# Turning normalized x in a two-layer attention kernel: four TensorE transposes, or a block move through DRAM with a VectorE transpose

### What does this kernel compute?

```python
# layer 0: H = 16 heads of 16
xn = layer_norm(x, norm_w, norm_b)
q = (xn @ q_w + q_b).reshape(Bx, Tx, H, -1)
k = (xn @ k_w + k_b).reshape(Bx, Tx, H, -1)
att = jnp.einsum('bnhl,bmhl->bnmh', q, k)
att = att + (1.0 - mask) * -1000000.0
att = jax.nn.softmax(att, axis=2)
v = ((xn @ v_w + v_b) * src_mask[:, :, None]).reshape(Bx, Tx, H, -1)
y = jnp.einsum('bnmh,bmhl->bnhl', att, v).reshape(Bx, Tx, Dx)
scale, shift = jnp.split((jax.nn.silu(emb) @ emb_w + emb_b)[:, None, :], 2, axis=2)
h = layer_norm(y, sb_norm_w, sb_norm_b) * (1.0 + scale) + shift
x = x + jax.nn.silu(h) @ out_w + out_b
# layer 1: the same frame around linear attention:
# q softmaxed over a head's 16, k over the rows; y = q @ (k^T v)
```

### What was edited?

From the seventh batch on (n >= 6) TensorE no longer turns normalized x. GpSimd writes it into a tile `xs` in an order of blocks of 32 columns, one turn earlier than before. One transfer stores `xs` in DRAM, and four transfers load it back so that blocks of 32 rows change places with blocks of 32 columns (`xB`). VectorE then turns each 32 x 32 block (`xF`). ScalarE rounds the high part from `xF` instead of PSUM, and the low part is now subtracted by GpSimd, at the head of its turn, instead of VectorE. The load of x and its statistics are one turn earlier too. The first six batches are worked as before.

```diff
@@ -40,6 +40,9 @@
 EARLY = 2
 
 RAMP = (2, 3)
+
+
+BY_BLOCK = 6
 
 
 def ok(n):
@@ -82,6 +85,7 @@
 def bass_cond_seq_kernel(nc, x, cond, mask_f, mask_i, weights, emb, cols, rows, ident_d, diag_d, fill, out):
     md = nc.dram_tensor("mask_parts", (B, 2, T), F32, kind="Internal").ap()
     nd = nc.dram_tensor("key_mask", (B, T), F32, kind="Internal").ap()
+    xd = nc.dram_tensor("x_normed", (B, 128, 2 * D), F32, kind="Internal").ap()
     yd = nc.dram_tensor("y_normed", (B, 128, 2, D), F32, kind="Internal").ap()
 
     with ExitStack() as ctx:
@@ -169,6 +173,8 @@
             irow = sb("irow", [B, T], I32, scope=first)
             mp = sb("mp", [B, 2, T], scope=first)
         own = [sb(f"u{i}", [128, 2, T]) for i in range(13)]
+        xs = sb("xs", [128, 4, 2, 2, 32])
+        xB, xF = (sb(n, [128, 2, T]) for n in ("xB", "xF"))
         W = [[w[:, n, :, :] for n in range(3)] + [Wo[l][:, :, :]] for l, w in enumerate((W0, W1))]
 
         units = [u[:, :, :] for u in own + later + last]
@@ -207,6 +213,7 @@
         s_x = [sem(f"s_x{i}") for i in range(2)]
         s_st, s_rs, s_xn, s_xtr, s_xT, s_xl = (sem(f"s_{n}") for n in ("st", "rs", "xn", "xtr", "xT", "xl"))
         s_w0, s_w1 = sem("s_w0"), sem("s_w1")
+        s_xd, s_xb, s_xf = sem("s_xd"), sem("s_xb"), sem("s_xf")
         s_lw = [sem(f"s_lw{i}") for i in range(3)]
         s_qm, s_qf, s_hi, s_lo = (sem(f"s_{n}") for n in ("qm", "qf", "hi", "lo"))
         s_in = [[sem(f"s_{c}in{i}") for i in range(RING)] for c in "qk"]
@@ -305,6 +312,20 @@
                 sp.wait_ge(s_lo, 2 * n + w + 1)
                 sp.dma_start(dst[1 + w:128:4, :, :], qp[w][:, 1, :, :]).then_inc(b, 16)
 
+            def xstore(n):
+                sp.wait_ge(s_xn, n + 1)
+                sp.dma_start(xd[n], xs[:, :, :, :, :].rearrange("p a i k c -> p (a i k c)")).then_inc(s_xd, 16)
+
+            def xblocks(n):
+
+                sp.wait_ge(s_xd, 16 * (n - BY_BLOCK + 1))
+                if n > BY_BLOCK:
+                    sp.wait_ge(s_xf, n - BY_BLOCK)
+                by_block = xd[n].rearrange("(b s) (a e) -> a s b e", s=32, a=4)
+                tile = xB[:, :, :].rearrange("p k t -> p (k t)").rearrange("p (b e) -> p b e", b=4)
+                for q in range(4):
+                    sp.dma_start(tile[32 * q:32 * q + 32, :, :], by_block[q]).then_inc(s_xb, 16)
+
             def c_in(n):
                 sp.wait_ge(s_cs, n + 1)
                 sp.dma_start(Qs[n % RING][SHIFTS, :, :], ct[:, :]).then_inc(s_cin[n % 2], 16)
@@ -346,11 +367,16 @@
                     sp.dma_start(out[n].rearrange("(k p) d -> p k d", p=128), x1[n % 7]).then_inc(e_out[n % 7], 16)
 
             for t in range(TURNS):
-                if ok(t + 2):
+                if ok(t + 2) and t < BY_BLOCK:
                     sp.wait_ge(s_xn, t + 1)
                     xload(t + 2)
+                if ok(t + 3) and t >= BY_BLOCK - 1:
+                    sp.wait_ge(s_xn, t + 2)
+                    xload(t + 3)
                 if ok(t - 5):
                     ystore(t - 5)
+                if ok(t + 2) and t + 2 >= BY_BLOCK:
+                    xstore(t + 2)
                 if t < RING:
                     sp.wait_ge(p_fill, 32 * t + 32)
                 if ok(t):
@@ -359,6 +385,8 @@
                     c_in(t - 2)
                 if ok(t):
                     parts(t, 1)
+                if ok(t + 2) and t + 2 >= BY_BLOCK:
+                    xblocks(t + 2)
                 if t + 1 < RING:
                     filled(t + 1)
                 if t == 0:
@@ -399,12 +427,24 @@
                 if n == 1:
                     return
                 g.wait_ge(s_rs, 3 * n + 3)
-                if n >= 1:
+                if n > BY_BLOCK:
+                    g.wait_ge(s_xd, 16 * (n - BY_BLOCK))
+                elif 1 <= n < BY_BLOCK:
                     g.wait_ge(s_xtr, n)
                 for k in range(2):
-                    ins = g.tensor_scalar(xn[:, k, :], xt[n % 2][:, k, :], nm[:, k:k + 1], rs[:, k:k + 1],
-                                          ALU.add, ALU.mult)
+                    if n < BY_BLOCK:
+                        ins = g.tensor_scalar(xn[:, k, :], xt[n % 2][:, k, :], nm[:, k:k + 1], rs[:, k:k + 1],
+                                              ALU.add, ALU.mult)
+                    else:
+                        ins = g.tensor_scalar(xs[:, :, :, k, :].rearrange("p a i c -> p i a c"),
+                                              xt[n % 2][:, k, :].rearrange("p (i a c) -> p i a c", i=2, a=4),
+                                              nm[:, k:k + 1], rs[:, k:k + 1], ALU.add, ALU.mult)
                 ins.then_inc(s_xn, 1)
+
+            def xlow(n):
+                g.wait_ge(s_xT, n + 1)
+                g.wait_ge(s_vm, n)
+                g.tensor_tensor(xT2[:, :, :].bitcast(F32R), xF[:, :, :], xT[:, :, :], ALU.subtract).then_inc(s_xl, 1)
 
             def ynorm(n):
                 g.wait_ge(s_yd, 8 * n + 8)
@@ -538,17 +578,23 @@
                     rs_(t - 3, 1, e_yn)
 
             for t in range(B):
+                if t >= BY_BLOCK:
+                    xlow(t)
                 if ok(t - 5):
                     ynorm(t - 5)
                 if ok(t - 2):
                     csplit(t - 2)
                 if ok(t - 1):
                     vmask(t - 1)
-                if ok(t + 1):
+                if t + 1 < BY_BLOCK:
                     xnorm(t + 1)
+                elif ok(t + 2):
+                    xnorm(t + 2)
                 if ok(t):
                     split(t, 0)
                     split(t, 1)
+                if t + 2 == BY_BLOCK:
+                    xnorm(t + 2)
             ynorm(B - 5)
             csplit(B - 2)
             vmask(B - 1)
@@ -618,11 +664,15 @@
                     exponents(n, g)
 
             def xturned(n):
-                a.wait_ge(s_xtr, n + 1)
+                if n < BY_BLOCK:
+                    a.wait_ge(s_xtr, n + 1)
+                    src = psX[:, :].rearrange("p (k t) -> p k t", k=2)
+                else:
+                    a.wait_ge(s_xf, n - BY_BLOCK + 1)
+                    src = xF[:, :, :]
                 if n >= 1:
                     a.wait_ge(s_vm, n)
-                a.activation(xT[:, :, :].bitcast(F32R), psX[:, :].rearrange("p (k t) -> p k t", k=2),
-                             ACT.Identity).then_inc(s_xT, 1)
+                a.activation(xT[:, :, :].bitcast(F32R), src, ACT.Identity).then_inc(s_xT, 1)
 
             def qk(n, w):
                 a.wait_ge(s_qm, 2 * n + w + 1)
@@ -668,7 +718,7 @@
                 if n >= 1:
                     a.wait_ge(e_tr, n)
                 else:
-                    a.wait_ge(s_xtr, B)
+                    a.wait_ge(s_xtr, BY_BLOCK)
                 for i in range(2):
                     ins = a.activation(xn[:, i, :], x1[n % 7][:, i, :], ACT.Identity, bias=nm[:, i:i + 1],
                                        scale=rs[:, i:i + 1])
@@ -1038,6 +1088,15 @@
                 v.tensor_tensor(xT2[:, :, :].bitcast(F32R), psX[:, :].rearrange("p (k t) -> p k t", k=2),
                                 xT[:, :, :], ALU.subtract).then_inc(s_xl, 1)
 
+            def xturn(n):
+
+                v.wait_ge(s_xb, 64 * (n - BY_BLOCK + 1))
+                if n > BY_BLOCK:
+                    v.wait_ge(s_xl, n)
+                v.transpose(xF[:, :, :].rearrange("p i t -> p (i t)").rearrange("p (q b s) -> p b q s", q=4, b=4),
+                            xB[:, :, :].rearrange("p k t -> p (k t)").rearrange("p (b q c) -> p b q c", b=4, q=4))\
+                    .then_inc(s_xf, 1)
+
             def vbias(n):
 
                 v.wait_ge(s_vm, n + 1)
@@ -1286,13 +1345,15 @@
                 if t in RAMP:
                     xlow(t)
                 maxima(t, 1)
-                if ok(t) and t not in RAMP:
+                if t < BY_BLOCK and t not in RAMP:
                     xlow(t)
                 if t == 0:
                     first_turn()
                 maxima(t, 2)
-                if t >= 1 and ok(t + 1):
+                if 1 <= t < BY_BLOCK - 1:
                     stats(t + 1, 0)
+                elif t >= BY_BLOCK - 1 and ok(t + 2):
+                    stats(t + 2, 0)
                 if ok(t - 5):
                     ystats(t - 5, 1)
                 if t == 1:
@@ -1301,9 +1362,13 @@
                 if t >= 4:
                     for_later(t - 4)
                 maxima(t, 4)
-                if t >= 1 and ok(t + 1):
+                if 1 <= t < BY_BLOCK - 1:
                     stats(t + 1, 1)
+                elif t >= BY_BLOCK - 1 and ok(t + 2):
+                    stats(t + 2, 1)
                 maxima(t, 5)
+                if t + 1 >= BY_BLOCK and ok(t + 1):
+                    xturn(t + 1)
                 maxima(t, 6)
                 if ok(t - 4):
                     divide(t - 4, 0)
@@ -1588,6 +1656,8 @@
             def qk(n, w):
                 if w == 0:
                     pe.wait_ge(s_xl, n + 1)
```

(4 more changed lines are left out.)

### Where does the old version spend its time?

One profiled execution on the slowest core, in us unless ns is written; L12 is line 12 of the kernel. 1 busy time (PEld: TensorE's weight loads), 2 busy tenths in 40 slices (PEclk: granted clock), 3 DMA queues, 4 the chain that ended last, 5 costly groups with the idle time before them and its releaser, 6 DMA issues.

```text
span 893.8 us, 23762 instructions
## 1 busy us (share of the span) xinstructions
PE 864.7 (97%) x8432; PEld 718.7 (80%) x8432; DVE 764.4 (86%) x1577; ACT 669.6 (75%) x1200; POOL 616.8 (69%) x1095
## 2 busy tenths in 40 slices
PE   5899999999999999999999899999999999999996
PEld 5677777777777777778776568999999999999996
DVE  5789999999999999999998667788888888888876
ACT  2257777777777767777777867888888888888875
POOL 3456575656666675757574268888888888888875
PEclk9999999999999999999999999999999999999999
DMA  7862535343443434443424303122222222222101
GB/s 250 266 196 102 185 115 176 123 166 133 153 145 138 159 138 150 143 154 131 167 106 157 122 32 127 46 85 86 86 87 85 89 88 88 86 83 86 38 31 59
DMA packets 77412, 108.54 MB, mean 121 GB/s; under 512 B 7088, under 2 KB 43408, under 8 KB 77168
## 3 DMA queue, kind: packets, MB, share of 16 engines
q1 hardware_dynamic: 77296, 107.03, 35.8%
HBM read 35.60 MB, written 16.88 MB: 59 GB/s over the span
## 4 chain that ended last, share of the span: by engine, by line
PE 89%; DVE 3%; issue 2%; POOL 2%; ACT 1%; DMA 1%; SPq 1%; DVEq 0%; POOLq 0%; ACTq 0%
PE psX L1426 15%; PE psY L1547 13%; PE psM L1426 10%; PE psT L1426 10%; PE psT L1526 6%; PE psT L1505 6%; PE psY L1426 5%; PE psY L1572 3%; PE psT L1437 3%; PE psM L1526 3%; PE psT L1716 3%; PE psY L1666 3%; PE psM L1437 3%; PE psM L1505 3%; PE psX L1584 2%
## 5 line engine op out<-in xcount | busy, mean ns | idle before, releaser
L1032 DVE TENSOR_REDUCE sb_cm<-psT 128x4 f32<-128x1024 f32 x168 | 202.6, 1216 | 12.5 <-PE psT L1526 12.3
L613 ACT ACTIVATE sb_P<-psT 128x1024 f32<-128x1024 f32 x176 | 177.6, 1025 | 27.8 <-PE psT L1505 13.4
L1547 PE MATMUL psY<-sb_P,sb_Vp 128*17 128x256 f32 x2048 | 129.4, 381 | 1.5 <-DVE sb_yr L1058 1.2
L1032 DVE TENSOR_REDUCE sb_cm<-psM 128x4 f32<-128x1024 f32 x88 | 107.1, 1217 | 7.5 <-PE psM L1526 7.4
L1426 PE MATMUL psX<-sb_xT,sb_W0h 128*128 128x256 f32 x488 | 93.7, 294 | 0.7 <-ACT sb_qp L632 0.7
L414 POOL TENSOR_SCALAR sb_ve<-sb_mv 128x2 f32<-128x2 f32 x32 | 7.3, 229 | 124.2 <-DVE sb_mv L1066 124.0
L613 ACT ACTIVATE sb_P<-psM 128x1024 f32<-128x1024 f32 x80 | 81.9, 1024 | 12.9 <-PE psM L1505 6.8
L1547 PEld LDWEIGHTS psY<-sb_P,sb_Vp 128*17 128x17 f32 x2048 | 50.1, 97 | 47.4 <-issue 4.7
L431 POOL TENSOR_TENSOR sb_qp<-sb_qp 128x512 fp32r<-128x512 f32 x64 | 82.0, 1281 | 5.3
L1526 PE MATMUL psT<-sb_Ks,sb_Qs 64*128 64x256 f32 x672 | 74.6, 304 | 2.6 <-DVE sb_cm L1032 1.6
L1426 PEld LDWEIGHTS psX<-sb_xT,sb_W0h 128*128 128x128 f32 x488 | 71.5, 192 | 5.4 <-ACT sb_qp L632 1.2
(11 more groups left out here) (206 smaller groups left out, 2587.1 us busy)
## 6 DMA issues: line engine op xcount, KB each, us to landing
sb_Qs<-sb_qp SPq DMA_DIRECT2D x96, 256.0 KB
sb_Ks<-sb_qp SPq DMA_DIRECT2D x96, 256.0 KB
sb_xt<-in_x SPq DMA_DIRECT2D x32, 256.0 KB, 3.1
y_normed<-sb_Yn SPq DMA_DIRECT2D x32, 256.0 KB, 2.0
sb_u<-in_x SPq DMA_DIRECT2D x32, 256.0 KB, 2.9
sb_u<-y_normed SPq DMA_DIRECT2D x32, 256.0 KB, 3.1
out<-sb_v SPq DMA_DIRECT2D x31, 256.0 KB, 2.2
sb_v<-key_mask SPq DMA_DIRECT2D x32, 128.0 KB, 3.5
```

The lines of the kernel that those rows point to most:

```text
L613: a.activation(P[G % 4][:, :], pairs[place["S", n, g][0]][:, :], ACT.Exp).then_inc(s_ex, 1)
L1032: v.tensor_reduce(cm[n % 2][:, 4 * j:4 * j + 4], scores, AX.X, ALU.max, negate=True).then_inc(s_mx, 1)
L1547: ins = pe.matmul(psY[32 * j:32 * j + 17, y0:y0 + T], Vp[n % RING][:, m, 4 * gr + j, :], Pj[:, c0:c0 + 256], start=(m == 0), stop=(m == 1))
```

### What were the times without the change?

| | us |
|---|---|
| median of 3 runs (lowest to highest) | 897.96 (896.14 to 899.01) |
| span of the profiled execution | 893.8 |
| TensorE matmul busy | 864.7 (97%) |
| TensorE weight load busy | 718.7 (80%) |
| VectorE busy | 764.4 (86%) |
| ScalarE busy | 669.6 (75%) |
| GpSimd busy | 616.8 (69%) |

### Faster or slower?

The kernel now needs 0.98% more time.

The changed kernel takes 905.62 us (median of 4 runs, 903.19 to 908.24) against 897.71 us before (4 runs). The ratio is 1.0098, with a 95% interval of 1.0073 to 1.0123: slower by 1%. The profiled execution has a span of 903.6 us against 893.8.

What follows compares the result with a forecast made beforehand. The prediction took TensorE as the bound in the first layer, VectorE right behind. 26 batches x 0.4 us kept gave 10.4 us, less about 1 us where the two ways meet: 888.5 us, from 880 to 899.

Steps and rivals of the forecast that it cites:

- about 1 us where the two ways of working meet: At the passage from TensorE transposes to the block move: a loss of about 1 us, taken off the 10.4 us gain.
- The steady gain: In each of 26 batches using the new way: 0.4 us kept of TensorE's 0.59 us, 10.4 us in all.
- 0.59 us of its own work: The four transposes ahead of the value matmuls: TensorE loses 0.59 us a batch, 15.3 us in all.
- a reduction 1.85 us later: After the transposes: TensorE already waited 0.42 us for VectorE's row-maximum reduction, and that wait grows when it arrives earlier.
- the 0.6 to 1.2 us estimated: VectorE's new transpose of 128x512 elements takes 0.6 to 1.2 us, replacing a 0.68 us subtraction.
- the 0.15 predicted: At the q product: low part ready at about 305.35 us, product beginning near 305.5, a margin of 0.15 us.
- The strongest way to the other side: Block transpose over 1.5 us, GpSimd's normalize slower, q product waiting: 0.3 us lost a batch, 906 us; slower's chance 0.15.

### Why was the prediction wrong?

I forecast 888.5 us, faster; it came out at 905.6 us, slower, outside the range of 880 to 899 us.

**The main cause is a stall at the handover**, the turns in which the kernel passes from TensorE's transposes to the block move. The prediction allowed "about 1 us where the two ways of working meet" and looked at steady turns only; this term of its sum failed. The kernel lost 12.9 us there in two turns. SyncE issues its transfers in the order of the program, and in the fifth turn a store of blocks that GpSimd finishes last (78.82 us) stood ahead of transfers needed sooner; the load of x for the eighth batch came at 87.87 us, and VectorE idled 10.6 us for it. With both put right in SyncE's order, and nothing else changed, the kernel took 892.4 us, 13.2 us less (12.5 us when each is taken against its own runs of the kernel before), and was faster than the kernel before (0.9958, interval 0.9943 to 0.9973). The handover then cost 0.7 us, so the 1 us would have been right for a kernel in that order. With the load alone put right it took 900.3 us, so the store that stood in the way cost time of its own.

**The clock made the stall longer.** In the kernel after, the granted clock was 1.00 until 85 us, 0.50 (the 1.2 GHz level) from 86 to 99 us and 1.00 (2.4 GHz) from 100 us on; with the handover mended it was 1.00 all through 80 to 100 us. It fell ahead of the longest wait: TensorE had been busy 0.83 of 2 us while it waited for held-up transfers, and its 7.0 us of idle time, for a reduction, began at 86.2 us. It rose at 99 us, after TensorE had been at work again from 93.2 us on, busy 2.29 of 3 us at 93 to 96 us and all of the next 3. Busy time of PE, PEld, DVE, ACT, POOL, clock and DMA share:

```profile
82.00:84.00 2.00, 0.83 (x12) 0.30 (x4) 0.00 (x0) 0.24 (x1) 0.00 (x0) 1.00 0.70 239
...
86.00:88.00 2.00, 0.16 (x4) 0.00 (x0) 0.00 (x0) 1.69 (x3) 0.00 (x0) 0.50 0.84 282
```

The Trainium skill, "TensorE: Matmul & The Clock Gate", Part 1, gives an idle or cold TensorE 1.2 GHz and a busy one 2.4. The trace agrees with these two levels. Four score matmuls took 0.80 us at 93.17 us and 0.51 us at 99.40. From the k product to the next scores it was 99.40 - 95.73 = 3.67 us, against 309.19 - 307.14 = 2.05 us in a steady turn, so about 1.6 us of the 12.9 us were the clock's. The clock dipped once more where the layers meet (0.67 at 524 to 527 us), where this trace falls another 1.4 us behind that of the kernel before; with the handover mended the clock stayed at 1.00 there and the drift was 0.3 us, but no run tried this by itself. Handover, steady turns and this drift come to 12.9 - 4.4 + 1.4 = 9.9 us, close to the 9.8 us between the two profiled spans.

**The steady gain was mis-sized: 0.17 us a batch instead of 0.4.** That TensorE loses 0.59 us of its own work was right. The prediction expected part of it to be lost to a reduction 1.85 us later, where it read that TensorE already waited 0.42 us. That was misread: the 0.42 us is idle time of the weight load; the value products ran on until 303.34 + 1.92 = 305.26 us, and TensorE was busy 100 of 100 us. The largest loss stands right at the value products instead. The kernel before, a steady turn:

```profile
300.83 0.65 PE L1426 MATMUL psX<-sb_W0h,sb_xT 128*128 128x256 f32 x4
...
302.40 0.42 DVE L1058 TENSOR_TENSOR sb_yr<-psY,sb_rd 128x256 f32<-128x256 f32 x1
...
303.88 1.22 DVE L1032 TENSOR_REDUCE sb_cm<-psT 128x4 f32<-128x1024 f32 x1
...
305.42 0.30 PEld L1526 LDWEIGHTS psT<-sb_Ks,sb_Qs 64*128 64x128 f32 x4
...
306.09 0.51 PE L1426 MATMUL psX<-sb_xT,sb_W0h 128*128 128x256 f32 x2
```

The kernel after, the same stretch:

```profile
311.24 0.65 PE L1494 MATMUL psX<-sb_W0h,sb_xT 128*128 128x256 f32 x4
...
311.92 0.69 DVE L1107 TENSOR_TENSOR sb_vb<-psX,sb_rb 128x512 f32<-128x512 f32 x1
...
312.81 0.42 DVE L1117 TENSOR_TENSOR sb_yr<-psY,sb_rd 128x256 f32<-128x256 f32 x1
...
313.38 1.92 PE L1615 MATMUL psY<-sb_P,sb_Vp 128*17 128x256 f32 x32 [0.16 <-DVE sb_yr L1117]
...
314.28 1.22 DVE L1082 TENSOR_REDUCE sb_cm<-psT 128x4 f32<-128x1024 f32 x1
...
315.23 0.30 PEld L1573 LDWEIGHTS psM<-sb_Qs,sb_Ks 64*128 64x128 f32 x4 [0.42 <-issue]
...
315.55 0.30 PEld L1594 LDWEIGHTS psT<-sb_Ks,sb_Qs 64*128 64x128 f32 x4
...
316.22 0.51 PE L1494 MATMUL psX<-sb_xT,sb_W0h 128*128 128x256 f32 x2
```

The end of the v product releases VectorE's addition of the bias, the reciprocal and the division stand behind it in VectorE's order, and the division releases the value products. In the kernel before, the division ended at 302.82 us, 0.07 us after the transposes had begun, so they hid the wait for it. From the last v group to the value products it was 303.34 - 300.83 = 2.51 us before, and is 313.38 - 311.24 = 2.14 us after: 0.37 of 0.59 us shows, and 0.22 us is now spent on the division and its release.

Of the 0.20 us between 0.37 and 0.17, VectorE's block transpose takes 0.11, with its waits: left out, a turn took 14.90 us instead of 15.01. The last 0.09 us stands behind the value products. From their start to the q product it was 306.09 - 303.34 = 2.75 us before and is 316.22 - 313.38 = 2.84 us after. There the weights of the second score group are loaded at 315.55 us, 0.05 us after VectorE's second reduction ended (315.50 us); in the kernel before, that reduction had ended 0.32 us ahead of the load (305.10 and 305.42 us). So the growing wait for a reduction that the prediction named does exist, at 0.09 us. That this reduction holds the load is read from these times; in a run that put VectorE's division ahead of its addition of the v bias, and so delayed the reductions, the same group waited 0.41 us for it and a turn grew by 0.43 us.

Leaving three of the four transposes out of the kernel before, with none of the new path, took 0.34 us of TensorE's order out and gave 0.28 us a turn (14.90 us). The transpose that was left (from 298.11 us) still covered the end of the division (298.18 us) there. The prediction's 0.4 us a turn left out the wait for the division and the block transpose. 26 x 0.17 = 4.4 us is what the steady turns really give; less the 0.7 us of a mended handover that is 3.7 us, and the kernel with the mended handover was measured 3.0 us below the kernel before (892.4 and 895.4 us).

**What held.** VectorE's transpose took 702 ns in the place of a 680 ns subtraction, within the 0.6 to 1.2 us estimated, and in steady turns it did not wait for its loads (0.0 us idle before it). The Trainium skill, "Vector Engine (DVE) Microarchitecture Reference", section 3.8, has the 32x32 transpose "Pipelined to sustain one element per cycle per lane." The trace agrees so far as the transpose of 512 elements a partition costs no more than 0.02 us above an elementwise operation on as many. GpSimd's subtraction took 1282 ns, and its normalize with permuted output 553 ns against 554. Groups at 150 to 480 us (busy us, mean ns, idle before):

```profile
L447 POOL TENSOR_TENSOR sb_xT<-sb_xF,sb_xT 128x512 fp32r<-128x512 f32 x23 | 29.5, 1282 | 0.8 <-ACT sb_xT L675 0.8
...
L439 POOL TENSOR_SCALAR sb_xs<-sb_xt,sb_nm,sb_rs 128x256 f32<-128x256 f32 x42 | 23.0, 553 | 2.3
...
L1096 DVE STREAM_TRANSPOSE sb_xF<-sb_xB 128x512 f32<-128x512 f32 x22 | 15.4, 702 | 0.0
```

The q product never waited for the low part: it was ready at 315.63 us and the product began at 316.22, a margin of 0.6 us rather than the 0.15 predicted. The strongest way to the other side, as the prediction named it (a block transpose over 1.5 us and a slow normalize), did not come about; that its 906 us lies near the measured 905.6 us is chance.

### What carries over to other kernels?

When a change brings a second way of working from some batch on, write out the first turns of it for every in-order queue: each transfer's place, what it waits for, and who needs what stands behind it. Time taken from the busiest engine counts only up to what the next operation there would wait for anyway, so look for the release just behind the removed work. An in-order engine's wait for a transfer can stand only behind the moment at which the transfer lands, so count its issue by the queue's clock, not by the turn's name.

### What did the runs show of the hardware?

A stall of transfers costs more than its wait: in the kernel with only the load put right, ScalarE waited 3.2 us for a head transfer and TensorE 1.8 us, and that turn took 92.2 - 71.5 = 20.7 us, 5.6 us more than in the kernel before (84.6 - 69.5 = 15.1 us); the granted clock was 0.50 in its last part (90 to 92 us). With VectorE's block transpose moved to an earlier place, the four block loads took the queue 2.0 us to issue (304.50 to 306.50) and the block transpose behind them began 1.46 us later, at 307.96 us.
